# A graph network on one core: the slots' norm beside the last dense tiles, scatters released by a count, and x loaded into three buffers

## The diff under test

It has these parts:

- The slots' norm gets ticks of its own in the loop, from tick 402 on (the loop's last slot tick is 415, the last dense tile's work ends at tick 405): in three ticks two groups are centred and squared, then one chain of Newton steps serves both, and they are scaled one tick later. Its tiles are moved to a part of SBUF that the dense tiles don't use.
- The scatters no longer wait for all dense results. VectorE works out, for each group, how many dense tiles have to be stored up to its last target. GpSimd loads these 25 counts (one for two groups) into registers ahead of the last step's gathers. SP counts stored dense tiles in `c_done`, and GpSimd waits for a pair's count and for the group's norm.
- In the dense steps 1 and 2, x has three buffers instead of two. Two tiles are turned ahead of the loop, and a tile's load is issued when the buffer's last reader is done.
- The store of xm (x and its index column) is issued one tick earlier. The last rows of x[target] are stored in consecutive units instead of two units in five, 46 instead of 35 of them ahead of the loop. The edges' rows are taken over from unit 12 on instead of unit 37.

The diff, cut to its core:

```diff
-ROW_AT = 37
+ROW_AT = 12
-XI_BEFORE = 35
+XI_BEFORE = 46
+NORM_AT = 402
...
+def dense_units():
+    return [(3, j) for j in range(B_TILES)] + [(4, j) for j in range(B_TILES)]
...
+        xi_n = [carve(GW) for b in range(3)]
+        sum_n = [carve(GT) for b in range(2)]
+        sq_n = h_c
...
-        x_t = [carve(GW) for b in range(2)]
+        x_t = [carve(GW) for b in range(3)]
...
+        DENSE_TICKS = ND + 13
+        TICKS = max(len(TICK) + 4, DENSE_TICKS, NORM_AT + 3 * PAIRS + 1)
+
+        def center_at(tick):
+            p, r = divmod(tick - NORM_AT, 3)
+            g = 2 * p + r
+            return g if p >= 0 and r < 2 and g < GROUPS else None
+
+        def newton_at(tick):
+            p, r = divmod(tick - NORM_AT, 3)
+            return p if r == 2 and 0 <= p < PAIRS else None
...
-            load_x(0)
-            load_x(1)
+            for j in range(3):
+                load_x(j)
...
-                    if j >= 1 and j + 1 < A_TILES:
-                        sp.wait_ge(S["x_turned"], j)
-                        sp.wait_ge(S["xm_ready"], j)
-                        load_x(j + 1)
-                if 2 <= n and n - 2 < NA and UA[n - 2][0] == 1:
-                    j = UA[n - 2][1]
+                    if j + 3 < A_TILES:
+                        sp.wait_ge(S["x_turned"], j + 1)
+                        sp.wait_ge(S["xm_ready"], j + 1)
+                        load_x(j + 3)
+                if xi_at < GROUPS:
+                    store_xi(xi_at)
+                    xi_at += 1
+                if 1 <= n and n - 1 < NA and UA[n - 1][0] == 1:
+                    j = UA[n - 1][1]
                     sp.wait_ge(S["xm_ready"], j + 1)
...
-                if n % 5 in (0, 2) and xi_at < GROUPS:
-                    store_xi(xi_at)
-                    xi_at += 1
...
+                q, due = divmod(tick - 13 - NB, 4)
+                if 0 <= q < B_TILES // 4 and due == 0:
+                    if q >= 1:
+                        for m in range(4 * (q - 1), 4 * q):
+                            dense_stored(NB + m)
+                        sp.sem_inc(S["c_done"], 4)
+                    for m in range(4 * q, 4 * q + 4):
+                        store_dense(NB + m)
+                if tick == NORM_AT - 3:
+                    for g in range(3):
+                        load_xi(g)
+                g = center_at(tick - 3)
+                if g is not None and g + 3 < GROUPS:
+                    load_xi(g + 3)
+            for m in range(B_TILES - 4, B_TILES):
+                dense_stored(NB + m)
+            sp.sem_inc(S["c_done"], 4)
...
+                        pool.wait_ge(S["need_set"], 1)
+                        stored_by = [pool.value_load(need[P - 1:P, pair_groups(p)[-1]:pair_groups(p)[-1] + 1], min_val=1, max_val=B_TILES)
+                                     for p in range(PAIRS)]
...
-            for b in range(NYB):
-                pool.wait_ge(d_stored[b], 16 * len(range(b, HALVES, NYB)))
             last_node = pool.to_reg(N - 1)
             for g in range(GROUPS):
+                if g % 2 == 0:
+                    pool.wait_ge(S["c_done"], stored_by[g // 2])
+                    pool.sem_inc(S["y_begun"], 1)
                 pool.wait_ge(S["l_y"], g + 1)
...
             turn_x(0)
+            turn_x(1)
...
-                if n < NA and UA[n][0] == 1 and UA[n][1] + 1 < A_TILES:
-                    turn_x(UA[n][1] + 1)
+                if n + 2 < NA and UA[n + 2][0] == 1:
+                    turn_x(UA[n + 2][1])
...
-                if 1 <= n <= NA and UA[n - 1][0] == 1 and UA[n - 1][1] + 1 < A_TILES:
-                    copy_turn(UA[n - 1][1] + 1)
-                    copy_xm(UA[n - 1][1] + 1)
+                if n + 1 < NA and UA[n + 1][0] == 1:
+                    copy_turn(UA[n + 1][1])
+                    copy_xm(UA[n + 1][1])
...
+                g = center_at(tick - 1)
+                if g is not None:
+                    square_s(g)
...
+            lasts = target[:, 0:TILES].rearrange("p (g u) -> p g u", u=GT)[:, :, GT - 1:GT]
+            TS(need.unsqueeze(2), lasts, float(N - 1), None, ALU.min).then_inc(S["need_step"], 1)
+            dve.wait_ge(S["need_step"], 1)
+            TS(need, need, 9, None, ALU.logical_shift_right).then_inc(S["need_step"], 1)
+            dve.wait_ge(S["need_step"], 2)
+            TS(need, need, 1.0, None, ALU.add).then_inc(S["need_set"], 1)
...
+            def newton_s(p):
+                groups = pair_groups(p)
+                for g in groups:
+                    dve.wait_ge(S["l_square"], g + 1)
+                    nc.vector.tensor_reduce(var_s[:, g % 2 * GT:g % 2 * GT + GT], v3(sq_n[g % 2], GT), AX_X, ALU.add).then_inc(S["l_var"], 1)
+                w = GT * len(groups)
+                for n in range(NEWTON_OPS):
+                    newton(n, S["l_newton"], p * NEWTON_OPS, S["l_var"], groups[-1] + 1, var_s[:, 0:w], newton_s_tiles, w)
...
+            def norm_s(tick):
+                if newton_at(tick - 1) is not None:
+                    for g in pair_groups(newton_at(tick - 1)):
+                        scale_s(g)
+                if center_at(tick) is not None:
+                    center(center_at(tick))
+                if newton_at(tick) is not None:
+                    newton_s(newton_at(tick))
...
+                if tick >= NORM_AT:
+                    norm_s(tick)
                 if last is not None:
                     s_pre(last)
...
-            for g in range(GROUPS + 1):
-                if g < GROUPS:
-                    center(g)
-                if g >= 1:
-                    scale(g - 1)
```

More of the change, by code:

```diff
@@ L51 @@
 NEWTON_OPS = 4 + 3 * NEWTON
-HALVES = 2 * GROUPS * STEPS
 GALL = GROUPS * STEPS
+PAIRS = (GROUPS + 1) // 2
 EARLY = 12224
@@ L94, in gnn_program @@
     UI = {u: n for n, u in enumerate(UA)}
+    DU = dense_units()
+    DI = {u: m for m, u in enumerate(DU)}
+    ND = len(DU)
+    NB = ND - B_TILES
     with ExitStack() as ctx:
@@ L123, in gnn_program @@
         nt2 = sb("nt2", [P, 16])
+        newton_b_tiles = (vhalf, rstd, nt1, nt2)
+        var_s = sb("var_s", [P, 16])
+        newton_s_tiles = tuple(sb(f"newton_s{i}", [P, 16]) for i in range(4))
+        rstd_s = newton_s_tiles[1]
+        need = sb("need", [P, GROUPS], I32)
         msgb = sb("msgb", [P, TILES * HID])
@@ L240, in gnn_program @@
         sq_b = [carve(BW) for b in range(2)]
[L241 to L244, removed]
         psum = ctx.enter_context(nc.psum_tensor("psum", [P, 8 * 4 * P], F32))
@@ L260, in gnn_program @@
             "ones_ready", "ones_used", "split_step", "counted", "s8_ready", "prefixed", "map_step", "map_set",
-            "x_loaded0", "x_loaded1", "x_turned", "x_turn_copied", "xm_ready", "xm_stored0", "xm_stored1",
+            "x_loaded0", "x_loaded1", "x_loaded2", "x_turned", "x_turn_copied", "xm_ready", "xm_stored0", "xm_stored1",
             "gr_ready", "gn_ready", "gz_ready", "r_ready", "z_ready", "pre_ready", "n_ready", "diff_ready", "gated", "h_ready",
@@ L271, in gnn_program @@
             "xi_loaded0", "xi_loaded1", "xi_loaded2", "l_resid", "l_sum", "l_center", "l_square", "l_var", "l_newton", "l_y", "y_put",
+            "need_step", "need_set", "c_done", "y_begun",
         ):
@@ L320, in d_loads @@
         def d_loads(m):
-            return sum(1 if i < B_TILES else 2 for i in range(m % 4, m + 1, 4))
+            return sum(1 if i < NB else 2 for i in range(m % 4, m + 1, 4))
         TICK = []
@@ L333, in slot_at, with pair_groups @@
             return TICK[tick] if 0 <= tick < len(TICK) else None
+        DENSE_TICKS = ND + 13
[7 more added lines that the diff above has]
+            return p if r == 2 and 0 <= p < PAIRS else None
+        def pair_groups(p):
+            return range(2 * p, min(2 * p + 2, GROUPS))
         def half_of(a, b):
@@ L404, in load_x @@
                 rows, parts = tile_rows(x, j, A_TILES, 1024)
-                sp.dma_start(x_t[j % 2][0:parts, :], rows).then_inc(S[f"x_loaded{j % 2}"], 16)
-            load_x(0)
-            load_x(1)
+                sp.dma_start(x_t[j % 3][0:parts, :], rows).then_inc(S[f"x_loaded{j % 3}"], 16)
+            for j in range(3):
+                load_x(j)
             while xi_at < XI_BEFORE:
@@ L470, in store_state, with dense_stored @@
                 sp.dma_start(slot_rows(slot_table[t + 1], g), h_c[G % 2]).then_inc(S[f"hc_stored{G % 2}"], 16)
+            def dense_stored(m):
+                sp.wait_ge(d_stored[m % NYB], 16 * uses(m, NYB))
             def load_dense(m):
-                j = m % B_TILES
+                step, j = DU[m]
                 if m >= 4:
                     sp.wait_ge(S["b_turned"], m - 3)
[L476 to L484, removed]
+                if (step - 1, j) in DI:
+                    dense_stored(DI[step - 1, j])
+                if m - 4 >= NB:
+                    sp.wait_ge(S["b_gn"], m - 3)
+                rows, parts = tile_rows(table[step - 1], j, B_TILES, 512)
```

(149 more changed lines are left out.)

## The program it belongs to

```python
i, j = edge_index[0], edge_index[1]          # src, dst
msg_base = relu(edge_attr @ W1.T + b1) @ W2.T + b2     # (50000, 64)
for _ in range(4):
    msg = msg_base * h[j]
    agg = segment_sum(msg, i, num_segments=100000)
    h = gru_cell(agg, h, W_ih, b_ih, W_hh, b_hh)       # h is (100000, 64) f32
...
y = x + h
out = (y - mean(y, -1)) / sqrt(var(y, -1) + 1e-5)
```

## Where the time went without the edit

| | before |
|---|---|
| median of 3 runs | 4115.44 us (4113.56 to 4116.35) |
| the profiled execution's own time | 4123.57 us |
| its span in the profile | 4121.5 us |
| mean granted clock of TensorE | 0.901 |

### Profiler output for the unedited kernel

One profiled execution on the slowest core, in us unless ns is written; L12 is line 12 of the kernel. 1 busy time (PEld: TensorE's weight loads), 2 busy tenths in 40 slices (PEclk: granted clock), 3 DMA queues, 4 the chain that ended last, 5 costly groups with the idle time before them and its releaser, 6 DMA issues.

```text
span 4121.5 us, 57411 instructions
## 1 busy us (share of the span) xinstructions
PE 3088.5 (75%) x14759; PEld 2095.5 (51%) x14759; DVE 3328.8 (81%) x8434; ACT 2188.7 (53%) x4853; POOL 2794.8 (68%) x2757
## 2 busy tenths in 40 slices
PE   5679699999997888888888889999989998400000
PEld 3432244444445666666666777777777776300000
DVE  7899767777777888878888889999989999899500
ACT  1210178888875666666666666666666665311000
POOL 7777706777707777757777577666377666577777
PEclk8689899999998999999999999999999999855555
DMA  7963867777745666656655556566554444322100
GB/s 98 123 76 50 85 166 205 217 214 213 219 150 132 151 145 148 143 129 150 146 145 142 141 150 153 146 155 153 141 139 127 130 127 113 78 63 62 37 20 18
DMA packets 693005, 535.89 MB, mean 130 GB/s; under 512 B 432080, under 2 KB 563419, under 8 KB 692685
## 3 DMA queue, kind: packets, MB, share of 16 engines
q1 hardware_dynamic: 604877, 431.59, 42.0%
q0 software_dynamic: 87808, 100.64, 13.2%
HBM read 315.80 MB, written 218.81 MB: 130 GB/s over the span
## 4 chain that ended last, share of the span: by engine, by line
DVE 19%; POOL 16%; PE 11%; issue 10%; ACT 2%; DMA 0%; DVEq 0%; ACTq 0%; POOLq 0%
POOL early L551 11%; POOL out_dram L610 5%; PE psum L753 2%; PE psum L770 2%; DVE early L1283 1%; DVE dense L1339 1%; DVE nt L1374 1%; PE psum L777 1%; DVE dense L1351 1%; PE psum L789 1%; PE psum L790 1%; DVE early L1320 1%; DVE nt L1372 1%; PE psum L739 1%; ACT early L909 1%
## 5 line engine op out<-in xcount | busy, mean ns | idle before, releaser
L551 POOL DMA_INDIRECT early<-table,src_row x1176 | 1212.2, 1031 | 574.5 <-issue 367.6
L753 PE MATMUL psum<-gate_w,early 128*128 128x256 f32 x3136 | 755.0, 384 | 0.8 <-DVE early L1295 0.8
L753 PEld LDWEIGHTS psum<-gate_w,early 128*128 128x128 f32 x3136 | 576.1, 194 | 66.1 <-DVE early L1295 1.3
L551 POOL DMA_INDIRECT early<-xm,src_node x392 | 413.1, 1054 | 222.6 <-issue 119.2
L704 PE MATMUL psum<-dense,gate_pair 128*128 128x512 f32 x1176 | 544.3, 599 | 5.3 <-DVE dense L1247 3.1
L551 POOL DMA_INDIRECT early<-edge_rows,edge_idx x392 | 374.0, 954 | 250.8 <-issue 232.5
L1295 DVE TENSOR_TENSOR_SCAN early<-early,psum 64x512 f32<-64x512 f32 x392 | 496.0, 1265 | 25.4 <-PE psum L739 24.3
L610 POOL DMA_INDIRECT out_dram<-msgb,rep_idx x392 | 399.6, 1019 | 152.8 <-issue 126.7
L551 POOL DMA_INDIRECT msgb<-x_dram,early x392 | 391.3, 998 | 119.3 <-issue 119.0
L770 PE MATMUL psum<-dense,gate_pair 128*128 128x256 f32 x1568 | 424.3, 393 | 60.3 <-ACT dense L915 60.1
L770 PEld LDWEIGHTS psum<-dense,gate_pair 128*128 128x128 f32 x1568 | 281.6, 190 | 157.6 <-ACT dense L915 127.4
(11 more groups left out here) (183 smaller groups left out, 6694.0 us busy)
## 6 DMA issues: line engine op xcount, KB each, us to landing
early<-run_mask SPq DMA_DIRECT2D x196, 256.0 KB
dense<-table SPq DMA_DIRECT2D x390, 128.0 KB
table<-dense SPq DMA_DIRECT2D x194, 256.0 KB, 2.3
table<-early SPq DMA_DIRECT2D x147, 256.0 KB
early<-table SPq DMA_DIRECT2D x147, 256.0 KB
xm<-dense SPq DMA_DIRECT2D x98, 260.0 KB, 4.1
table<-dense SPq DMA_DIRECT2D x195, 128.0 KB
dense<-x_dram SPq DMA_DIRECT2D x195, 128.0 KB
```

The lines of the kernel that those rows point to most:

```text
L551: pool.indirect_dma_start(out=o, out_offset=None, in_=rows, in_offset=bass.IndirectOffsetOnAxis(ap=idx, axis=0)).then_inc(s, 16)
L753: mm = nc.tensor.matmul(slot_gates[k % 2][:, u, :], X[k % 2][:, u * P:(u + 1) * P], gate_w[:, :], start=False, stop=(u == 3), skip_group_c ...
```

## Expected

The prediction took GpSimd's indirect DMAs to bound the kernel's end. Its terms, -23 (norm) + 2 (last gather's slip) + 2 (count waits) - 5 (head) = -24 us, gave 4091 us, range 4078 to 4106.

## On the chip

Change in run time: +0.42%.

| | before | changed |
|---|---|---|
| median | 4115.35 us (4111.89 to 4123.6, 6 runs) | 4133.58 us (4130.84 to 4137.01, 6 runs) |
| ratio to before | 1 | 1.0042, 95% interval 1.0029 to 1.0055 |
| span of the profiled execution | 4121.5 us | 4131.7 us |

The profiled execution of the kernel before (4123.57 us) was at the upper end of its runs, that of the changed kernel (4133.45 us) at its median. The two traces therefore differ by 10.2 us where the medians differ by 18.2 us, and some microseconds of difference between the traces belong to the run and not to the change.

What follows compares the result with a forecast made beforehand.

Steps and rivals of the forecast that it cites:

- the norm beside the last ticks is worth 23 us: Kernel's end: the first two groups' norm is finished before the last gather, scatters follow it at once, about -23 us.
- the end of the loop would slip only a little: Last gather: VectorE's norm work between slot ticks, about 14 us, makes it slip by 1 to 3 us.
- The 2 us that it gave to the waits for the count of stored tiles: Count waits and semaphore steps of 25 pairs at the scatters: claimed to add about 2 us.
- the third x buffer gives 5 us at the head: Head: third buffer removes TensorE's 10.47 us wait for x; waits for xm stores give back about half, leaving -5 us.
- the register loads are free: Before the last step's first gather: 25 loads behind a 51.35 us wait, some 15 us to spare after, taken as 0.
- The strongest way to the other side: Register loads over 1.5 us each and VectorE's stretched last ticks lose about 35 us, time near 4126 us; slower 0.04.

## Afterwards

### Why the forecast of 4091 us, a gain, was wrong

**What made the kernel slower.** The main cause is the number of x[target] stores that SP issues in one series ahead of the loop of dense steps 1 and 2, 46 instead of 35. The x loads and xm stores that the loop needs stand behind them in SP's program order. In the changed kernel the first xm store went out at 541.69 instead of 507.57 us, ScalarE waited 47.76 us for it, and the loop ended 33.95 us later than before, nearly all of it (32.6 us) lost by the third of its 196 units. With the stores' and rows' schedule put back alone the kernel took 4090.19 us (0.9951 of the kernel before), and with 46 stores in the otherwise old kernel 4132.73 us (1.0053). How much the series costs differs between executions: the 23 stores took 68.18 us in the changed kernel's trace and 57.67 us in the trace with the register loads moved ahead, whose head is the same. Among the experiments, which ran on one chip, the schedule cost 30.6 us (4110.65 against 4080.05 us, register loads moved ahead in both).

**The second loss.** 25 register loads on GpSimd between the last wait of step 3 and the first gather of step 4 took 15 us, of which 9.5 us reached the slot ticks. With the loads moved ahead of that wait alone, the kernel took 4110.65 us (1.0008) instead of 1.0042 of the time before. With both mended it took 4080.05 us (0.9922), 28.6 us faster than the kernel before.

**The sum in the two traces.** The slots' first tick came 33.2 us late, 8.9 us were regained up to the end of step 3, and the register loads cost 9.5 us, so step 4 began 33.9 us late and its last 13 ticks 34.0 us. The end gave back 23.1 us (24.9 us of the gap ahead of the first scatter, less 1.8 us by which the last gather slipped), and the scatters themselves took 0.7 us less: 10.2 us in all, the difference of the two spans.

**The step that the norm beside the last ticks is worth 23 us: right.** It argued that GpSimd's indirect DMAs bound the end and that the first scatter could follow the last gather at once. The gap between the last gather and the first scatter went from 26.12 to 1.26 us. That the end of the loop would slip only a little was right too: VectorE stretched the last 13 slot ticks from 53.1 to 89.1 us (scan to scan), but the last gather, less the 34.0 us by which the whole loop was late, slipped by 1.8 us (forecast: 1 to 3). The slot ticks themselves could slip 36 us because the scatters of the first groups run meanwhile. The 2 us that it gave to the waits for the count of stored tiles did not show: from first to last scatter it took 525.5 us, and 526.2 us before.

**The step that the third x buffer gives 5 us at the head: it failed.** The forecast saw one wait, 10.47 us of TensorE for the third tile of x, took it away, and allowed about half of it for the xm stores. It took the loop as otherwise unchanged, and so put the larger number of stores ahead of it at nothing, without a reason. The rows to price it were there: in the kernel before, 13 such stores held SP for 36.49 us, 2.8 us each, and the x load that TensorE waited for was issued right behind them. Eleven more at that price are 31 us. The third buffer, with the tile turned ahead and the earlier xm store, did work: with the old schedule of stores it took 11.5 us from the first unit to the third (11.1 us with the loads moved as well), against 20.8 us before. With 46 stores it is worth next to nothing, because the xm stores stay behind the series: among the experiments the third unit started at 539.7 us with three buffers and at 541.6 us with two. That fits that the longer series cost 24 us in the old kernel and the whole schedule 30.6 us in the changed one, which had the third buffer's gain to lose.

**The step that the register loads are free: it failed by the slack.** The forecast saw that the loads come behind the 51 us wait, and took them as 0 because the pause after it was believed to have some 15 us to spare. They took 0.57 us each (297 ns for the load, 147 ns for an operation on the register, and gaps), 15 us in all, and the slack was only 15 - 9.5 = 5.5 us.

**The strongest way to the other side** was told as register loads of over 1.5 us and a stretched end, 4126 us in all. The time came out near that, but for another reason: the loads took 0.57 us each and cost 9.5 us, the stretched ticks 1.8 us, and the head, which that sentence did not have, 34 us. That the time is near is luck.

**Earlier rows bring nothing in the traces.** With the edges' rows taken 25 units earlier, GpSimd's wait for the last xm store is longer, 194.0 instead of 103.5 us, and from the third unit to the last the loop takes 734.7 us, and 733.4 us before. No run changed this alone. With the xm store issued one unit earlier, GpSimd gathers for step 1 sooner by 2.6 us, measured from the loop's last unit, but the first slot scan follows that unit after 13.9 to 14.9 us in the four kernels that have it, and after 14.4 and 14.6 us in the two that don't.

**What stays open.** In the changed kernel's trace, 9 of the 34 us lost at the head were regained between the first slot scan of step 1 (33.2 us late) and the last of step 3 (24.4 us late), with no edit there. Over all six traces that stretch takes 1699.7 to 1709.2 us; the kernel before (1708.6 us) and the changed kernel with the stores' schedule put back (1709.2 us) are both at the upper end. So it does not simply follow the change, and the profiled execution of the kernel before was 8 us above its median. This looks like spread between executions; no run settles it.

### What to carry to other kernels

A transfer moved ahead of a loop is not free when the loop's own transfers are issued by the same queue: count what stands in front of the loop's first load and first store, and price it by the same series in the trace, not by what one such DMA costs alone. Anything added between the wait that ends last and the work it releases is paid in full beyond the slack, however idle the engine looks; put it ahead of the wait. And where a bound engine runs its work in order, the engines that feed it may be slowed a great deal, as VectorE's last ticks were, as long as the first piece is ready when it comes.

### What the runs showed of the hardware

The same store of 256 KB in runs of 256 bytes held SP for 0.51 us when it was issued alone and for about 3 us (68.18 us for 23) in a series. The first two of the 23 still took 0.52 and 1.17 us. During the series the DMA engines were busy for 90% or more of the time while they moved little; the DMA view of the changed kernel from 466 to 536 us:

```profile
DMA  9999999999999999999999999999999999999999
...
DMA packets 25246, 8.42 MB, mean 120 GB/s; under 512 B 23646, under 2 KB 24037, under 8 KB 25245
```

94% of the packets were under 512 bytes. In the dense steps that follow, the same execution moved up to 216 GB/s (the eighth of its 40 slices, 723 to 826 us) with the engines at 7 tenths:

```profile
DMA  7962897777644666655555655656545544422000
GB/s 100 123 74 46 87 167 210 216 215 209 186 142 122 151 152 143 149 139 144 146 145 142 154 139 149 154 152 153 141 124 132 131 128 120 96 71 73 23 20 19
```

The Trainium skill, in "DMA: Bandwidth & Descriptors", section "Specifications", states 512 bytes as the smallest transfer that reaches line rate; the trace agrees in direction, 120 GB/s at nearly full engines with packets of 334 bytes on average (8.42 MB / 25246). No run here changed the packets' size or the queue, so that full DMA engines hold SP is read from these rows and not shown by an experiment.

So the time that such a store holds SP is not its own alone: the same store took 0.51 us and about 3 us in one trace. The Trainium skill's "Perfetto Trace Analysis", section "What "DMA-bound" means", reads a solid stretch of DMA slices on the issuing engine's track as the generation of descriptors. By the rows here the slice also holds time beyond that, which is read as waiting for the full DMA engines.

A load of a register from SBUF on GpSimd took 0.57 us with what goes with it (13.8 us from the first to the last of 25, so 13.8 / 24), and such loads are not counted as busy time: they show as idle time whose releaser is "issue".
